# Row maxima of the attention scores for four heads at once, and dense units done whole in one slot

### What is the reference?

```python
def attention(h, Wqkv, bqkv, Wproj, bproj):
    B, L, _ = h.shape
    qkv = (h @ Wqkv + bqkv).reshape(B, L, 3, H, HD)
    q, k, v = jnp.moveaxis(qkv, 2, 0)
    scale = HD ** (-0.5)
    attn = jnp.einsum('blhd,bmhd->bhlm', q, k) * scale
    attn = jax.nn.softmax(attn, axis=-1)
    out = jnp.einsum('bhlm,bmhd->blhd', attn, v).reshape(B, L, D)
    return out @ Wproj + bproj
...
h = attention(h, Wqkv, bqkv, Wproj, bproj)
x = x + gate_msa * h
```

### What does the change do?

The scores for the row maxima are no longer made from the stacks of one head (96 rows: high and low parts), but from the high parts alone, as they stand in `qk_hi`: 32 rows for each head, four heads in the four groups of 32 partitions, four matmuls one after the other into four PSUM banks. A step is one block of 128 queries and 512 keys for four heads (before: 128 queries and 1024 keys of one head), and VectorE reduces it with two instructions. The two halves of the keys are joined by a minimum of the negated maxima once for each group of four heads. A group of four heads has 16 steps; one stands in every second slot, 16 + 3 steps ahead of the heads instead of 8 + 3, and the first 19 run before the first head. All four banks of `s_max` are one buffer now, and the row of maxima always goes to the first of them. Each dense unit is done whole at the end of one slot, and the table of places, the order of VectorE's statistics and the slot of the row of maxima are adapted.

```diff
 RING = 4
 LAG = 3
 DVE_PAIRS = (7,)
-SM_USES = GPB + 1
-
-SM_AHEAD = 3
-ROW_AT = 8 - SM_AHEAD
+GH = 4
+STEPS = 2 * GPB
+LEAD = 3
+ROW_AT = 4
...
-    neg_max = sb("neg_max", [P, 2, GPB], BF16)
+    neg_half = sb("neg_half", [P, 2, GH, GPB, 2], BF16)
+    neg_max = sb("neg_max", [P, 2, GH, GPB], BF16)
...
     p_places = {1: [("p", 0), ("p", 1), ("p", 2)], 2: [("p", 3), ("p", 4), ("p", 5)], 3: [("p", 6), ("p", 7)]}
-    STARTS = {1: (3,), 2: (3, 6), 3: (0, 3, 6)}
+    PLACES = {1: (2,), 2: (2, 6), 3: (2, 4, 6)}
 
     dense, order, bg_at, sp_at = [], [], {}, {}
     for b in range(NB):
@@ -168,16 +169,15 @@
         for h in range(H):
             if (h == 0 and b) or (h == 4 and b + 1 < NB):
                 for r in range(8):
-                    mine[h, r] = (("o" if h == 0 else "x", r // 4, r % 4), 0, 1)
+                    mine[h, r] = ("o" if h == 0 else "x", r // 4, r % 4)
             elif h in places:
-                for at, task in zip((0, 3) if h == H - 1 else STARTS[len(places[h])], places[h]):
-                    for part in range(2):
-                        mine[h, at + part] = (task, part, 2)
+                for at, task in zip(PLACES[len(places[h])], places[h]):
+                    mine[h, at] = task
                     if task[0] == "a" and late_units[task[1]][1] % 3 == 1 and late_units[task[1]][0] == "ada":
-                        mine[divmod(8 * h + at + 2, 8)] = (("c", late_units[task[1]][1] // 3), 0, 1)
+                        mine[h, at + 1] = ("c", late_units[task[1]][1] // 3)
             for r in range(8):
-                if (h, r) in mine and mine[h, r][1] == 0:
-                    task = mine[h, r][0]
...
         h, r = divmod(8 * h + r - slots, 8)
-        task, part, parts = dense[b].get((h, r), (None, 0, 0))
-        return task if part == parts - 1 else None
-
-    def max_step(h, r, last):
-
-        n, i = divmod(8 * h + r + 8 + SM_AHEAD, 8)
-        return (n, i) if n < H or not last else None
+        return dense[b].get((h, r))
+
+    def max_step(b, h, r):
+
+        at = 8 * (H * b + h) + r
+        q = STEPS + LEAD + at // 2
+        return q if at % 2 and q < NB * KC * STEPS else None
 
     def v_places(half, j, lo_part):
...
-                    mm = projection(out[:], task[1], range(2 * part, 2 * part + 2))
+                    mm = projection(out[:], task[1], range(KC))
                 elif kind == "qk":
-                    if part == 0 and task[1] == 0:
+                    if task[1] == 0:
                         pe.wait_ge(bg_lo, sp_at[b, ("x", task[2], 3)] + 1)
-                    mm = cols_product(out[:], task[1], task[2], range(2 * part, 2 * part + 2))
+                    if task[2] == 0:
+                        pe.wait_ge(stack_in[NST - 1], 16 * HEAD_DMAS * (HEADS_OF_SLOT * b + task[1] % KC + 1))
+                    mm = cols_product(out[:], task[1], task[2], range(KC))
                 else:
 
-                    mm = rows_product(out[:, 256 * part:256 * part + 256], 2 * task[2] + part, U_QKV + 2,
-                                      slice(256 * task[1], 256 * task[1] + 256), range(KC))
-                if part == parts - 1:
-                    mm.then_inc(bg_full, 1)
-
-            def scores_for_max(b, h, i):
-
-
-                q, k = q_st[h % NST], k_st[h % NST]
+                    for k in range(2):
+                        mm = rows_product(out[:, 256 * k:256 * k + 256], 2 * task[2] + k, U_QKV + 2,
+                                          slice(256 * task[1], 256 * task[1] + 256), range(KC))
+                mm.then_inc(bg_full, 1)
+
+            rows_made = 0
+
+            def scores_for_max(q):
+
+                (b, g), (i, j) = divmod(q // STEPS, KC), divmod(q % STEPS, 2)
+                if i == 0 and j == 0 and b:
+                    pe.wait_ge(bg_lo, max(sp_at[b - 1, ("qk", c, 1)] for c in (g, KC + g)) + 1)
+                if q:
+                    pe.wait_ge(sm_free, 2 * q)
+                if rows_made:
+                    pe.wait_ge(mrow_done, rows_made)
+                for e in range(GH):
+                    part = slice(e * HD, (e + 1) * HD)
+                    mm = nc.tensor.matmul(s_max[e // 2][:, e % 2, :], qk_hi[part, g, i * P:(i + 1) * P],
+                                          qk_hi[part, KC + g, j * TILE:(j + 1) * TILE], start=True, stop=True)
+                mm.then_inc(sm_full, 1)
+
+            def row_of_maxima(n, steps):
+                nonlocal rows_made
+                group, e = divmod(n, GH)
+                pe.wait_ge(nm_done, group + 1)
+                pe.wait_ge(sm_free, 2 * steps)
+                if rows_made:
+                    pe.wait_ge(mrow_done, rows_made)
+                rows_made += 1
+                nc.tensor.matmul(s_max[0][0:GPB, 0, 0:P], neg_max[:, group % 2, e, :], t["ident_row"][:],
+                                 start=True, stop=True).then_inc(mrow_full, 1)
+
+            def scores_for_exp(b, h, i):
+
+                half, kc = i // 8, i % 8
                 if i == 0:
                     pe.wait_ge(stack_in[h % NST], b * (16 * HEAD_DMAS * HEADS_OF_SLOT) + 16 * HEAD_DMAS * (h // NST + 1))
-                if i == 1:
-                    pe.wait_ge(mrow_done, b * H + h + 1)
-                else:
-                    pe.wait_ge(sm_free, b * (GPB * H) + GPB * h + max(i - 1, 0) + 1)
-                for j in range(2):
-                    mm = nc.tensor.matmul(s_max[(SM_USES * h + i) % 2][:, j, :], q[0:STACK, i * P:(i + 1) * P],
-                                          k[0:STACK, j * TILE:(j + 1) * TILE], start=True, stop=True)
-                mm.then_inc(sm_full, 1)
-
-            def row_of_maxima(b, h):
-                e = h % 2
-                pe.wait_ge(sm_free, b * (GPB * H) + GPB * h + GPB + 1)
-                nc.tensor.matmul(s_max[(SM_USES * h + GPB) % 2][0:GPB, 0, 0:P], neg_max[:, e, :], t["ident_row"][:],
-                                 start=True, stop=True).then_inc(mrow_full, 1)
-
-            def scores_for_exp(b, h, i):
-
-                half, kc = i // 8, i % 8
-                if i == 0:
                     pe.wait_ge(mrow_in[h % 2], b * (8 * H) + 16 * (h // 2 + 1))
 
...
 
-                        step = max_step(h, r, last)
-                        late_step = r in (ROW_AT, ROW_AT + 1)
-                        first = r % 4 == LAG and (h, r) in dense[b]
-                        if first:
-                            dense_piece(b, h, r)
+                        step = max_step(b, h, r)
+                        late_step = r == ROW_AT + 1
                         if step and not late_step:
-                            scores_for_max(b, *step)
+                            scores_for_max(step)
                         scores_for_exp(b, h, 2 * r)
                         scores_for_exp(b, h, 2 * r + 1)
                         if r >= LAG:
@@ -606,10 +610,10 @@
                         elif b:
                             use_pair(b - 1, H - 1, r - LAG + 8)
                         if r == ROW_AT and (h + 1 < H or not last):
-                            row_of_maxima(b, h + 1)
+                            row_of_maxima(H * b + h + 1, min(STEPS + LEAD + 4 * (H * b + h) + r // 2, NB * KC * STEPS))
                         if step and late_step:
-                            scores_for_max(b, *step)
-                        if (h, r) in dense[b] and not first:
+                            scores_for_max(step)
+                        if (h, r) in dense[b]:
                             dense_piece(b, h, r)
 
             pe.wait_ge(sil_done, 1)
@@ -653,11 +657,11 @@
                     mm.then_inc(wk_full, 1)
             pe.wait_ge(consts, 2)
             pe.wait_ge(r_lo, R_END)
-            for i in range(GPB):
-                scores_for_max(0, 0, i)
-            row_of_maxima(0, 0)
-            for i in range(SM_AHEAD):
-                scores_for_max(0, 1, i)
+            for q in range(STEPS):
+                scores_for_max(q)
+            row_of_maxima(0, STEPS)
+            for q in range(STEPS, STEPS + LEAD):
+                scores_for_max(q)
             pe.wait_ge(k_rows, NST)
             for b in range(NB):
...
-                nc.scalar.copy(mrow[h % 2][:], s_max[(SM_USES * h + GPB) % 2][0:GPB, 0, 0:P]).then_inc(mrow_done, 1)
+                nc.scalar.copy(mrow[h % 2][:], s_max[0][0:GPB, 0, 0:P]).then_inc(mrow_done, 1)
 
             def place_row(b, h):
-                act.wait_ge(mrow_done, b * H + h + 2)
+                act.wait_ge(mrow_done, b * H + h + 1)
                 act.dma_start(q_st[h % NST][STACK:STACK + 1, :].rearrange("p (i n) -> p i n", i=GPB),
                               mrow[h % 2][:]).then_inc(mrow_in[h % 2], 16)
 
...
 
-            def take_max(b, h, i):
-                e = h % 2
-                dve.wait_ge(sm_full, b * (GPB * H) + GPB * h + i + 1)
-                nc.vector.tensor_reduce(neg_max[:, e, i:i + 1], s_max[(SM_USES * h + i) % 2][:], AX_XY, ALU.max,
```

(79 more changed lines are left out.)

### What does the profiler show before the change?

The page is one execution under the profiler, slowest core; times in us unless marked ns, Lnnn a source line. Parts: engine busy times, 40 slices in busy tenths (PEclk is TensorE's granted clock), DMA queues, the critical chain, the costliest instruction groups (busy, mean ns, idle before and its releaser), DMA issues.

```text
span 2776.6 us, 47073 instructions
## 1 busy us (share of the span) xinstructions
PE 2577.7 (93%) x19022; PEld 1312.1 (47%) x19228; DVE 1706.7 (61%) x2466; ACT 988.1 (36%) x1722; POOL 1182.5 (43%) x791
## 2 busy tenths in 40 slices
PE   8788998999988999988599999999999999999997
PEld 3334555555545555444244444444444444444443
DVE  4477777777777777786365565336553365533654
ACT  4235555555546555566242122111121111211221
POOL 1056886978787877999300211003110031100310
PEclk9899999999999999999799999999999999999999
DMA  3141102211130102210342000100010000100001
GB/s 139 54 143 35 28 21 81 64 24 24 37 101 26 24 24 61 79 25 13 114 167 91 8 8 31 39 0 8 8 37 33 1 8 8 54 16 1 8 8 68
DMA packets 47479, 119.45 MB, mean 43 GB/s; under 512 B 10031, under 2 KB 10183, under 8 KB 41854
## 3 DMA queue, kind: packets, MB, share of 16 engines
q1 hardware_dynamic: 46238, 116.26, 12.9%
q10 hardware_dynamic: 1024, 0.13, 0.0%
HBM read 72.04 MB, written 18.96 MB: 33 GB/s over the span
## 4 chain that ended last, share of the span: by engine, by line
PE 49%; DVE 1%; issue 0%; DMA 0%; POOL 0%; DVEq 0%; POOLq 0%
PE hid L1279 24%; PE acc L1294 24%; PE tp L1259 2%; DMA fx<-x_dram 0%; DVE fh_lo L1414 0%; DVE fh_hi L1412 0%; DVE fgated L1467 0%; DVE fstats L1435 0%; DVE wf_lo L1423 0%; DVE xn L1450 0%; POOL frstd L1380 0%; DVE fx L1470 0%; DVE fmv L1440 0%; DVE fvar_eps L1442 0%; DVEq L1468 0%
## 5 line engine op out<-in xcount | busy, mean ns | idle before, releaser
L852 POOL TENSOR_TENSOR p_lo<-p 128x1024 f16<-128x1024 f32 x448 | 866.5, 1951 | 329.0 <-ACT p L758 328.3
L758 ACT ACTIVATE p<-s_exp 128x512 f32<-128x512 f32 x1024 | 562.7, 596 | 478.0 <-PE s_exp L560 469.1
L996 DVE TENSOR_REDUCE neg_max<-s_max 128x1 bf16<-128x1024 f32 x512 | 621.6, 1220 | 155.4 <-PE s_max L543 144.5
L1329 ACT ACTIVATE fr<-hid,cols 128x512 f32<-128x512 f32 x256 | 176.0, 688 | 967.2 <-PE hid L1279 965.3
L1380 POOL TENSOR_TENSOR frstd<-fvar_eps,minus_half 128x4 f32<-128x4 f32 x25 | 25.6, 1023 | 1073.0 <-DVE fvar_eps L1442 1073.0
L1412 DVE CAST a_hi<-fr 128x512 f16<-128x512 f32 x256 | 123.3, 482 | 566.3 <-ACT fr L1329 566.2
L1279 PE MATMUL hid<-fh_hi,wf_hi 128*128 128x512 f16 x1024 | 389.1, 380 | 6.6 <-DVE fh_lo L1414 6.6
L1279 PE MATMUL hid<-fh_hi,wf_lo 128*128 128x512 f16 x1024 | 388.9, 380 | 4.0 <-issue 0.2
L1294 PE MATMUL acc<-wf_hi,a_lo 128*128 128x512 f16 x1024 | 388.1, 379 | 2.9
L1294 PE MATMUL acc<-wf_hi,a_hi 128*128 128x512 f16 x1024 | 388.1, 379 | 0.0
L1294 PE MATMUL acc<-wf_lo,a_hi 128*128 128x512 bf16 x968 | 366.9, 379 | 0.0
(11 more groups left out here) (192 smaller groups left out, 2993.5 us busy)
## 6 DMA issues: line engine op xcount, KB each, us to landing
fx<-x_dram SPq DMA_DIRECT2D x10, 1024.0 KB, 4.8
fgates<-in_w SPq DMA_DIRECT2D x10, 1024.0 KB, 4.8
xt<-in_x SPq DMA_DIRECT2D x8, 1024.0 KB, 9.1
q_st<-qk_hi SPq DMA_DIRECT2D x128, 64.0 KB, 2.0
k_st<-qk_hi SPq DMA_DIRECT2D x128, 64.0 KB, 2.0
xr<-in_x SPq DMA_DIRECT2D x32, 256.0 KB, 3.7
x_dram<-xr SPq DMA_DIRECT2D x32, 256.0 KB, 2.4
out<-fx SPq DMA_DIRECT2D x8, 1024.0 KB, 5.1
```

Of the source, the lines that this page charges most:

```text
L758: nc.scalar.activation(p32[:, r % RING, i % 2, :], s_exp[i % 2][:], ACT.Exp, scale=SCALE).then_inc(exp_done, 1)
L852: nc.gpsimd.tensor_tensor(p_lo[r % RING][:].rearrange("p c n -> p (c n)"), flat, flat.bitcast(BF16)[:, 1::2], ALU.subtract).then_inc(lo_po ...
L996: nc.vector.tensor_reduce(neg_max[:, e, i:i + 1], s_max[(SM_USES * h + i) % 2][:], AX_XY, ALU.max, negate=True).then_inc(sm_free, 1)
L1329: nc.scalar.activation(r32[n % 4][:], src, func, bias=bias, scale=scale).then_inc(r32_full, 1)
```

### What were the times without the change?

| what | value |
|---|---|
| time, median of 3 runs | 2779.13 us (2778.63 to 2784.34) |
| time of the profiled execution | 2778.36 us |
| its span | 2776.6 us |
| busy: TensorE | 2577.7 us (93%) |
| busy: VectorE | 1706.7 us (61%) |
| busy: ScalarE | 988.1 us (36%) |
| busy: GpSimd | 1182.5 us (43%) |
| mean granted TensorE clock | 0.975 of full |

### What was predicted before the run?

The prediction took the last engine to change by head: TensorE with three dense units, GpSimd with none. 2779 less 64 (TensorE) plus 42 (prologue) is 2757, plus 8 for new waits: 2765 us, range 2718 to 2812.

### What happened to the run time?

Slower: a run takes 4.0% more time than it did.

The changed kernel takes 2892.78 us (median of 4 runs, 2887.20 to 2898.77) against 2778.88 us before (median of 4 runs too): ratio 1.0405, 95% interval 1.0381 to 1.0430. The profiled execution took 2891.82 us, its span is 2890.0 us.

A forecast was written before the change was run, and what follows sets the result against it.

The forecast's parts named there:

- longer prologue: Before the first head: 16 steps of two reductions, 3.0 us each, 49 us against about 10; about 42 us more in all.
- TensorE's saving per step: Maxima's matmuls in the heads: four in four row groups take about 0.35 us, a head pays 1.4 instead of 3.4 us.
- the price of the single buffer: All four banks as one buffer: matmuls and reductions of a step alternate; new waits take back 8 us of the gain.
- The path to a slower kernel: Dense heads: nearly full VectorE stalls TensorE about 1.2 us each, leaving some 25 us gain against 42: 2796 us; slower 0.36.
- the lag of three pairs: Slots with whole dense units: single slots get longer, but this lag should cover that; no time was put on it.
- The 64 us from shorter TensorE work: Some 32 of 64 heads are held by TensorE; 2.0 us come free in each, 64 us in all.

### Why was the prediction wrong?

The forecast was 2765 us (range 2718 to 2812), a little faster; measured are 2892.78 us, 114 us more than before. The main cause is that all four PSUM banks of the maxima's scores became one buffer, so that TensorE and VectorE take turns on it. In the heads TensorE waits 55.1 us ahead of the maxima's matmuls and 46.7 us ahead of the rows of maxima, where it waited 7.8 us in all for such reductions before. With the same banks as two buffers of two heads each, the first wait is 4.3 us and the kernel takes 2792.05 us; the same kernel with only the second buffer's use forbidden takes 3096.19 us. Of the 113.4 us between the two profiled spans 73.9 lie in the heads and 36.8 in the longer prologue, which was forecast.

- **The longer prologue was right.** The prediction had 16 steps of about 3.0 us ahead of the first head and 42 us more in all. The steps took 2.9 to 3.1 us, the first row of maxima came 36.8 us later, and the first head's scores 37.6 us later (168.44 us against 130.88). A part of the old prologue fell away with it, a wait of 7.0 us for the stacks of the first head, which the maxima no longer read. Three other kernels with this same prologue had the first row 3 to 4 us earlier, so the size is good to that much.
- **TensorE's saving per step was right.** It was put at 0.35 us for four matmuls in four row groups; they took 0.33, against 0.43 for a pair before. That is 2.1 us a head (8 x 0.43 less 4 x 0.33). Half of the pair's 0.43 us, which the 0.35 was taken from, is 0.22, and no row stood behind the rest, so some of the closeness is luck. The Trainium skill, "TensorEngine Tiling (Array Packing)", section Theoretical Speedup, gives up to 4 times for a dimension of at most 32. Here it is 2.6 times (two pairs, 0.86, over 0.33).
- **The step that failed is the price of the single buffer,** for which the prediction took back 8 us. With it the heads were to be 56 us shorter (64 less 8); they took 73.9 us more, as TensorE's idle time in them grew by 99.6 us. The prediction counted reductions as unchanged work of VectorE's and did not follow the order of its program: in a slot behind a whole unit the low part of that unit comes first, it waits for the unit and for ScalarE, and only then the 2.35 us of reductions begin that the next row or step needs. With the reductions put first for the q, k and v units the kernel took 2836.82 us. The Trainium skill, "TensorEngine Tiling (Array Packing)", section PSUM Bottleneck, says that tiling does not speed up the emptying of PSUM, which may become the bottleneck. The trace agrees: 0.33 us of matmuls stand against 2.35 us of reductions in a step.
- **The clock was left out.** The granted clock in the heads fell from 0.97 to 0.91, which took some 62 us: behind one gap of 1.18 us it was 0.50 for some 3 us, and matmuls started 0.42 us apart instead of 0.22, while behind another of 1.23 us it stayed at full. With additional matmuls put into such gaps the clock was 0.98 and the kernel 35 us faster (2857.67 us), although TensorE did more. Why one gap brings the clock down and another does not stays open.
- **The path to a slower kernel was named but too small.** The prediction had, as its way to be wrong, stalls of about 1.2 us in each dense head through the single buffer, and 2796 us. The stalls were about 1 us (55 of them in 55.1 us, 49 in 46.7), but there were two in most heads, and the lower clock came on top.
- **That the lag of three pairs covers the longer slots of whole units was right in the kernel before and wrong beside the single buffer.** Whole units alone, with the old maxima, gave 2760.81 us against 2779.72, though TensorE's waits for the low part of the exponentials from VectorE grew from 13.9 to 34.9 us. In the changed kernel the halves put back gave 2845.07 us, 48 us less than with whole units.
- **The 64 us from shorter TensorE work were not seen.** The closest test is the kernel with two heads at once in two buffers, which saves less (0.11 us a pair, so some 0.9 us a head). Busy time times clock in its heads is 994 us (1046.30 x 0.95), against 1045 (1056.03 x 0.99) for whole units with the old maxima, yet the heads took 1162.0 and 1157.5 us: against the 51 us saved stand some 42 that the lower clock took and 14.2 of more idle time. The largest wait is nearly the same in both, for the low part of the exponentials (39.2 and 34.9 us). Why the clock is lower there stays open. So does what four heads at once would give with a second buffer: all eight banks are in use, and it was not tried.

### What carries over to other kernels?

Before matmuls are packed so that they need more PSUM at once, count the buffers that are left: with one, the engines take turns, and the shortest matmul waits for the whole reduction. Follow the reader's program order, not its busy share: whatever stands ahead of the reduction, and what that waits for, is added to each turn. Price the gaps of TensorE with the clock behind them, read from windows of a few microseconds, and test that price by filling the gaps, since not every gap has it.

### What was not expected of the hardware?

- Two matmuls in two row groups take as long as four in four: with two heads at once a step had 0.32 us from its start to the next work (the lines below), with four 0.33, and the old pair, one after the other on 96 rows, 0.43. So two row groups gain 0.11 us a pair where four gain 0.27.

```profile
322.28 0.39 PE L544 MATMUL s_max<-qk_hi 32*128 32x512 f16 x2
322.60 0.61 PE L567 MATMUL s_exp<-q_st,k_st 97*128 97x512 f16 x2
```

- The sum of TensorE's idle time does not tell the clock. In the heads it was idle 101.5 us at a clock of 0.99 (whole units, old maxima), 114.2 at 0.97 (kernel before), 115.7 at 0.95 (two buffers), but 128.0 at 0.98 with the added matmuls.
